# Cross-attention with a gated output on one core: bias dots and their bounce moved up, x cast moved ahead on ScalarE

**Trace summary.** How to read it: one execution, slowest core, us unless ns; L and a number is a source line. 1 busy time by engine, 2 the same in 40 slices (tenths; PEclk the granted TensorE clock), 3 DMA queues, 4 the chain that set the end, 5 groups by cost and what they waited for, 6 DMA issues and landing times.

```text
span 417.1 us, 7360 instructions
## 1 busy us (share of the span) xinstructions
PE 398.4 (96%) x2386; PEld 364.0 (87%) x2386; DVE 315.5 (76%) x645; ACT 231.2 (55%) x587; POOL 142.3 (34%) x118
## 2 busy tenths in 40 slices
PE   7999999999974999999999999999999999999993
PEld 4889986888854999999999999999999999999991
DVE  4686556564511689989989889899899898898975
ACT  5644243234303567667576676675675766766652
POOL 0005034536646334333333324334243242342200
PEclk9999999999995999999999999999999999999996
DMA  7993542568687368879788786888878788697311
GB/s 262 397 406 126 148 136 109 196 220 281 216 303 244 130 205 241 233 244 235 217 237 230 242 251 214 233 234 237 225 229 225 235 257 219 225 229 253 124 76 75
DMA packets 42601, 91.79 MB, mean 220 GB/s; under 512 B 4574, under 2 KB 4574, under 8 KB 41924
## 3 DMA queue, kind: packets, MB, share of 16 engines
q1 hardware_dynamic: 41236, 88.59, 68.3%
q10 hardware_dynamic: 1152, 2.10, 1.5%
q0 software_dynamic: 176, 0.64, 0.5%
HBM read 64.30 MB, written 27.01 MB: 219 GB/s over the span
## 4 chain that ended last, share of the span: by engine, by line
PE 85%; DMA 4%; ACT 3%; DVE 3%; POOL 2%; issue 2%; ACTq 0%; DVEq 0%
PE psum L415 49%; PE psum L335 16%; PE psum L441 4%; PE psum L442 4%; PE psum L447 3%; PE psum L448 3%; PE psum L358 3%; PE psum L427 2%; DMA sb_row<-sb_dram 2%; DMA sb_dram<-sb_c 1%; DMA wkT_raw<-in_wkT 1%; POOL v_st L798 1%; POOL wg L798 1%; POOL xT L798 1%; ACT vT L484 1%
## 5 line engine op out<-in xcount | busy, mean ns | idle before, releaser
L415 PE MATMUL psum<-ws,xT 128*128 128x296 f32 x1536 | 229.8, 304 | 0.0
L415 PEld LDWEIGHTS psum<-ws,xT 128*128 128x128 f32 x1536 | 220.7, 190 | 5.7
L798 POOL TENSOR_TENSOR xT<-x_raw,xT 128x512 fp32r<-128x512 f32 x64 | 83.1, 1300 | 169.5 <-ACT xT L603 169.5
L775 DVE SCALAR_TENSOR_TENSOR out_sb<-prod_sb,out_factor,x_rows 128x512 f32<-128x512 f32 x64 | 105.0, 1640 | 0.3 <-issue 0.3
L595 ACT ACTIVATE tanh_sb<-gx 128x512 f32<-128x512 f32 x64 | 40.5, 632 | 90.9 <-DVE gx L757 90.9
L765 DVE SCALAR_TENSOR_TENSOR prod_sb<-tanh_sb,psum 128x512 f32<-128x512 f32 x64 | 44.0, 687 | 28.1 <-ACT tanh_sb L595 28.1
L757 DVE SCALAR_TENSOR_TENSOR gx<-psum,rinv,gx 128x512 f32<-128x512 f32 x64 | 47.3, 740 | 5.9 <-PE psum L442 5.9
L562 ACT ACTIVATE gx<-psum 128x512 f32<-128x512 f32 x64 | 38.3, 598 | 13.6 <-DVE sc L733 11.7
L603 ACT ACTIVATE xT<-x_raw 128x512 fp32r<-128x512 f32 x60 | 37.8, 632 | 1.5
L441 PE MATMUL psum<-v_ext,wT 128*128 128x512 f32 x64 | 29.1, 455 | 2.2 <-ACT wT L584 2.0
L335 PE MATMUL psum<-wg,vT 128*128 128x512 f32 (+1 forms) x120 | 29.6, 394 | 1.0 <-DVE vT L629 0.9
(11 more groups left out here) (77 smaller groups left out, 433.3 us busy)
## 6 DMA issues: line engine op xcount, KB each, us to landing
x_rows<-in_x SPq DMA_DIRECT2D x32, 512.0 KB, 6.7
out_y<-out_sb SPq DMA_DIRECT2D x64, 256.0 KB, 4.7
x_raw<-in_xT SPq DMA_DIRECT2D x60, 256.0 KB, 6.0
v_ext<-v_dram SPq DMA_DIRECT2D x32, 308.0 KB
v_dram<-v_st SPq DMA_DIRECT2D x18, 512.0 KB, 3.3
v_ext<-v_dram SPq DMA_DIRECT2D x16, 204.0 KB
ctxT_raw<-in_ctxT SPq DMA_DIRECT2D x4, 624.0 KB, 10.7
ctx_rows<-in_ctx SPq DMA_DIRECT2D x4, 616.0 KB
```

The costliest lines, as they stand in the source:

```text
L415: last = pe.matmul(ps[:, h, 0:HN], xT[b % 2][:, s, c, q], ws[b % 2][:, m, c, h, :], start=(c == 0 and (s, m) == PRODUCTS[0]), stop=(c == C ...
L775: dve.scalar_tensor_tensor(out_sb[:, t, :], prod_sb[:, n % 2, :], out_factor[:, t:t + 1], x_rows[b % 2][:, t, :], ALU.mult, ALU.add).then_ ...
L798: pool.tensor_tensor(dst, src, f32(hi_), ALU.subtract).then_inc(made, 1)
```

**Timings so far.**

| | us |
|---|---|
| median of 3 runs | 418.3 (418.06 to 418.54) |
| the profiled execution | 418.89 |
| its span | 417.1 |
| busy: PE 398.4, DVE 315.5, ACT 231.2, POOL 142.3 | |

**Task.**

```python
qp = q @ Wq + bq                                   # q = x, (16, 512, 512)
kp = k @ Wk + bk                                   # k = v = context, (16, 77, 512)
vp = v @ Wv + bv
w = jnp.einsum('bqd,bkd->bqk', qp, kp) * scale     # scale = 1 / sqrt(512)
w = jax.nn.softmax(w, axis=-1)
x = jnp.einsum('bqk,bkd->bqd', w, vp)
gate = jnp.concatenate((qp, x), axis=-1) @ Wg + bg
x = x * mask[..., None]
x = x * jax.nn.sigmoid(gate)
return x + q0                                      # q0 = q
```

**Patch.** It has four parts; none adds or removes arithmetic.
- `ctx_dot`: two dots in iteration 1, three in 2 to 5, two in 6, none later; `sb_c` is made at the end of iteration 6 instead of 9.
- The bounce goes from POOL's queue to SP's: store in iteration 7 ahead of the second load of x rows, load in iteration 9 ahead of `load_vext(0)`.
- ACT: `split_x` goes from the end of an iteration to behind `exps`, ahead of `tanh_tile` and `high_probs`.
- For the last tile (n = 64) `high_probs` goes ahead of `tanh_tile` on ACT, and `low_probs` ahead of `product` on DVE.

PE's order is the same. In the changed kernel lines 37 and up are moved down; L603 is L612 there, L595 is L604, L775 is L787.

```diff
--- before.py
+++ after.py
@@ -37,6 +37,9 @@
 
 
 SB_ORDER = [12, 13, 14, 15] + list(range(12))
+
+
+SB_TILE = 6
 
 PRODUCTS = [(HI, HI), (HI, LO), (LO, HI)]
 
@@ -289,6 +292,10 @@
             for k in range(KT):
                 if k == KT - 1:
                     sync.wait_ge(job_done, J["v", KT - 1] + 1)
+
+                    sync.wait_ge(sb_out, 16)
+                    sync.dma_start(sb_row[:, :, :, :].rearrange("p h k b -> p (h k b)"),
+                                   sb_dram.rearrange("(a k) b -> a (k b)", a=1).broadcast_to([P, KEYS])).then_inc(sb_in, 16)
                     wait_stored(2)
                     load_vext(0)
                 store_v(k)
@@ -303,6 +310,8 @@
                     sync.wait_ge(dots_made, DOT["sb", 7] + 1)
                     load_rows(0, 0)
                 if k == 7:
+                    sync.wait_ge(sb_made, 1)
+                    sync.dma_start(sb_dram, sb_c[:, :]).then_inc(sb_out, 16)
                     load_rows(0, 1)
             store_vg(KT - 1)
             load_vext(1)
@@ -609,14 +618,16 @@
                 elif n == NT:
                     exps(n - 1)
                     x_part(n - 1)
-                if n >= 2:
-                    tanh_tile(n - 2)
-                if n <= NT:
-                    high_probs(n - 1)
                 if n == 1:
                     split_x(0)
                 if n < NT - T:
                     split_x(n)
+                if n == NT:
+                    high_probs(n - 1)
+                if n >= 2:
+                    tanh_tile(n - 2)
+                if n < NT:
+                    high_probs(n - 1)
 
         @block.vector
         def _(dve):
@@ -690,6 +701,7 @@
                     dve.tensor_tensor(btot_c[:, :], gb_c[:, :], bg_c[:, :], ALU.add).then_inc(btot_made, 1)
                     dve.wait_ge(mask_in, 16)
                     dve.tensor_scalar(half_mask[:, :], mask_c[:, :], 0.5, None, ALU.mult).then_inc(half_made, 1)
+            dots_of = [[], SB_ORDER[0:2]] + [SB_ORDER[i:i + 3] for i in range(2, B, 3)] + [[]] * (KT - SB_TILE)
             for k in range(KT + 1):
                 if k >= 1:
                     n = KROWS[k - 1]
@@ -698,12 +710,12 @@
                 if k == 1:
                     for c in range(0, C, 2):
                         lo(wg2[:, LO, c], wg2_raw[:, c], wg2[:, HI, c], wg2_hi, c + 1, wg2_lo[0])
-                if 1 <= k <= B // 2:
-                    ctx_dot(SB_ORDER[2 * k - 2])
+                for b in dots_of[k][:1]:
+                    ctx_dot(b)
                 if 1 <= k < KT:
                     add_bv(k)
-                if 1 <= k <= B // 2:
-                    ctx_dot(SB_ORDER[2 * k - 1])
+                for b in dots_of[k][1:]:
+                    ctx_dot(b)
                 if k >= 1:
                     n = KROWS[k - 1]
                     if k == 1:
@@ -716,7 +728,7 @@
                         dve.wait_ge(vg_lo, k - 1)
                     dve.wait_ge(job_done, J["vg", k - 1] + 1)
                     dve.tensor_tensor(vg_f[0:n, :], bank[bank_of(J["vg", k - 1])][0:n, :], btot_row[0:n, :], ALU.add).then_inc(job_drained, 1)
-                if k == KT - 1:
+                if k == SB_TILE:
                     dve.wait_ge(dots_made, DOT["sb", SB_ORDER[-1]] + 1)
                     dve.memset(sb_c[:, :], 0.0).then_inc(sb_filled, 1)
                     dve.wait_ge(sb_filled, 1)
@@ -787,9 +799,11 @@
                     gate(n - 2)
                 if n <= NT:
                     row_factors(n - 1)
+                if n == NT:
+                    low_probs(n - 1)
                 if 2 <= n <= NT + 1:
                     product(n - 2)
-                if n <= NT:
+                if n < NT:
                     low_probs(n - 1)
 
         @block.gpsimd
@@ -837,18 +851,10 @@
                     place_mt(0)
                 if k in (7, 8):
                     xT_lo_of(0, range((k - 7) * C // 2, (k - 6) * C // 2))
-                if k == KT:
-
-                    pool.wait_ge(sb_out, 16)
-                    pool.dma_start(sb_row[:, :, :, :].rearrange("p h k b -> p (h k b)"),
-                                   sb_dram.rearrange("(a k) b -> a (k b)", a=1).broadcast_to([P, KEYS])).then_inc(sb_in, 16)
                 if k >= 1:
                     n = KROWS[k - 1]
                     pool.wait_ge(vg_hi, k)
                     lo(v_st[(k - 1) % 2][0:n, LO, D:2 * D], vg_f[0:n, :], v_st[(k - 1) % 2][0:n, HI, D:2 * D], vg_lo)
-                if k == KT - 1:
-                    pool.wait_ge(sb_made, 1)
-                    pool.dma_start(sb_dram, sb_c[:, :]).then_inc(sb_out, 16)
             pool.wait_ge(job_done, NJ)
             pool.memset(f32(ws[1][:, :, :, :, 0:HK + 1]), 0.0).then_inc(ws_cleared, 1)
             for s in range(2):
```

**Predicted.** PE was bound by a stall plus slow clock (11.1 us), then by DVE's 4.407 us per tile. Gains 2.7 + 3.6 + 0.6, less 0.2, make 6.7: 418.89 to 412.2 profiled, median 411.6, range 405.0 to 416.5.

**Outcome.** The kernel now needs 1.0% less time.

The changed kernel takes **414.5 us** (median of 4 runs, 413.57 to 414.9), the kernel before 418.4 on the same chip (4 runs): a ratio of 0.9898, interval 0.9871 to 0.9925. The forecast was 411.6, between 405.0 and 416.5. The change is faster, by 3.9 us (1.0%) instead of 6.7, and its time is that of the rival "the clock falls once more" (414.7).

A forecast was written before the change was run, and what follows sets the result against it.

The forecast's parts named there:

- the clock falls once more: Rival, main loop at tile 3: the clock drops again, the start gives -0.6 us, median 414.7; chance 0.15.
- the stall and its bounce: Start of main loop: with sb_c bounced sooner, PE's 8.3 us wait for the exponentials goes; sb_row lands at 119.9.
- what is late next: Attends of tiles 0 and 3: v_ext lands at 129, x chunk at 144.5; of 11.1 us only 2.7 arrive.
- leaves no second idle: Start of main loop: PE idles from 125.4 to 129, the slow stretch costs nothing more, no later idle; gain 2.7 us.
- The bound of the prediction: Lower bound of the start's gain, -0.6 us: PE's wait before tile 3's attend drops the clock again, costing 2.77.
- Nothing ahead of it in the queue gets less: SP queue: the first x chunk of batch 2 still lands at 144.5, 10.2 us after its issue in the profile before.
- the cast, 3.6: Tiles 16 to 60: with the x cast behind the exponentials, out_sb runs free, period 4.407 becomes 4.326; 3.6 us gained.
- the tail, 0.6: Last tile: attend about 1.0 us sooner, tanh some 0.35 later; gain between 0.3 and 1.0, taken as 0.6 us.
- The queue is not late: Rival, start of main loop: v_ext and x land in time with PE, gain 11.1 there, 403.0 us; chance 0.17.
- DVE stays the limit: Rival, main loop: another two-input DVE instruction is held instead of out_sb, 3.6 us missing, 415.2; chance 0.08.
- Slower: Rival, batch 2: ACT waits for every x chunk, delaying attends; four chunks at 2.1 us, 420.0; chance 0.08.
- at most 0.4 x 4: Value loop, iterations 2 to 5: a third dot held by POOL makes DVE 0.4 us late each, at most four times.

The follow-up runs named there:

- e7: The changed kernel with v_ext loads cut at multiples of 16 rows, dots spread over seven value tiles, and early tiles reordered on ACT and DVE: 406.05 us, ratio 0.9704.
- e6: The changed kernel with SP's wait for all value stores moved behind the first x chunk of batch 2: 413.51 us, ratio 0.9888.
- e2: The kernel before with only the x cast (split_x) moved behind the exponentials: 414.65 us, ratio 0.9883.
- e1_bounce: The kernel before with only the dots, the bias and its bounce moved, ACT and DVE in their old order: 415.35 us, ratio 0.9897.
- e5: The kernel before with only each v_ext load cut into a multiple of 16 rows and a rest: 417.02 us, ratio 0.9961.
- e4: The changed kernel with each v_ext load cut into a multiple of 16 rows and a rest, same bytes: 406.47 us, ratio 0.9697.
- e3: The changed kernel with the x cast in its old place for the first 8 tiles: 410.94 us, ratio 0.9802.

**Why the prediction was wrong in size.**

**Right: the stall and its bounce.** The wait for the exponentials went, as forecast. PE went from its 30 products (119.08 + 4.27) into the turn of tile 0 with no idle time between, so `sb_row` was in time, but barely: issued at 112.25 it took 9.3 us and not 7.14, and landed at 121.6, where the prediction had 119.9 and needed 121.05; PE itself was 0.57 later. In e7, where PE was as early as before, it was late by 0.5.

**Right: what is late next.** `v_ext` and then the first x chunk of batch 2, in this order. The attend of tile 0 started at 130.50 (forecast: landing at 129), ACT waited for x, and the gain at the start was cut short there.

**Wrong: "leaves no second idle".** This is the step that failed. The prediction wrote that PE idles first near 125.4, that "the slow stretch then lies where DMA is the limit, costs nothing more, and leaves no second idle. Hence 2.7". The first half held: the slow stretch from 130 to 134 lay ahead of the wait for x and cost nothing, and in e6 a longer one cost nothing either. The second did not follow from it. The clock was back by 134, PE ran three tiles at full speed, came to the attend of tile 3 at 145.3 and waited 2.84 us; the clock fell again, and that slow stretch lay behind the last wait, where nothing hid it.

Two sizes add up to the miss: the attend at 148.10 instead of 146.7, 1.4 us, because x landed at 145.9 and not at 144.5 (12.15 us from its issue, against 10.2); and 1.3 us for the second fall (e6). 2.7 - 1.4 - 1.3 = 0.0, and measured were -0.1. The fall cost 1.3 us, not the 2.77 of before that the prediction's bound had taken over. The bound of the prediction named this case (-0.6), and the forecast dropped it; the rival "the clock falls once more" is this mechanism at its place. "Nothing ahead of it in the queue gets less", and so it lands as before, was too kind: it landed later, though issued 0.6 sooner. What made it later was not isolated, but it is not the bounce's new place alone: in e2, which has the old one, the cast starts at 145.00, and the chunk took 11.6 us from its issue at 133.3. Nor do the 0.2 us for the two SP issues show in it: the chunk was issued sooner, not later.

**Right: the cast, 3.6.** Measured 3.6 in the change and in e2. `out_factor` took the place of `out_sb` beside POOL and grew from 0.16 to 0.50 us in most tiles, hidden, as forecast. The prediction had it by the rule of the Trainium skill (SBUF, "Who interferes with whom"), that a DVE instruction with two SBUF inputs contends with one of GpSimd that reads SBUF; the trace agrees, for operands of one element per partition too.

**Right by accident: the tail, 0.6.** Measured 0.5, but not by the sum's steps. Rows of the last tile, first of the change, then of e1_bounce, whose tail is ordered as before:

```profile
405.79 0.47 PE L450 MATMUL psum<-v_ext,wT 128*128 128x512 f32 x1 [0.83 <-ACT wT L593]
...
407.69 0.75 DVE L769 SCALAR_TENSOR_TENSOR gx<-psum,rinv,gx 128x512 f32<-128x512 f32 x1
```

```profile
407.89 0.47 PE L450 MATMUL psum<-v_ext,wT 128*128 128x512 f32 x1 [1.95 <-ACT wT L593]
...
408.63 0.75 DVE L767 SCALAR_TENSOR_TENSOR gx<-psum,rinv,gx 128x512 f32<-128x512 f32 x1 [0.19 <-PE psum L451]
```

From the last turn (404.63; 405.61 in e1) the first gate product starts 1.16 instead of 2.28 us later: 1.1 sooner, as forecast (1.0). But the last gate on DVE starts 3.06 against 3.02 later, since `product` and `out_sb` of the tile before now stand ahead of it: by itself the new order gained nothing. The 0.5 us are the clock's. The window of before at the end of its last tile has it at the lower level:

```profile
410.00:412.00 2.00, 1.57 (x4) 1.16 (x4) 1.33 (x4) 0.00 (x0) 0.00 (x0) 0.56 0.06 26
```

In that profiled execution the attend of the last tile took 0.76 us, in the change, e1, e2 and e5 it took 0.47, and all seven kernels take 8.4 to 8.5 us from the last turn to the end, with the old tail (e1, e2, e5) or the new. So 0.5 us of the profile of before was a fall of the clock, behind an idle time of 1.95 us that e1, e2 and e5 have too, without the fall. At most the edit, which leaves 0.83 of this idle time, makes such a fall rarer; that wasn't tried.

**The rivals.** "The queue is not late" would have needed even engines; e4 made them even and reached 406.5, 3.5 above its 403.0, with held dots and 2.2 us of waiting for a store as what was then late. "DVE stays the limit" fell with the 4.326 us per tile. "Slower" asked for four late chunks; one was late.

**What to carry to other kernels.**

When a stall that covered the late transfers goes, read off what is next in the same queue, and don't put new work that waits for that queue ahead of the critical engine's work: the same cast cost 4.0 us in the early tiles (e3 against the change, by the ratios) and gained 3.6 in the others. Where DMA is late at a mean share of 0.6 to 0.8, look at the row counts of the transfers before their bytes. Give an engine that can be held up (here DVE, beside POOL) new work only where its idle time covers the held duration, and not only the free one. Count a slow stretch of the clock only where no wait follows it; and look for it in the profile of before at the end as well as at the start, for such a row is not the kernel's work.

**What the runs showed that was not expected.**

- **Cutting DMAs into more pieces made them sooner.** 10 loads of `v_ext` instead of 5, the same bytes: the wait for them went from 4.4 us to none (e4).
- **A one-element operation held for 2.9 us.** `out_factor` of tile 0 (128x1) takes 0.16 us free and took 2.91 beside POOL's copies of `ws`, 3.74 us for two; it held `low_probs` behind it. In e7, behind `low_probs`, it took 1.06 and held nothing (e7).
- **Dots were held in the value loop too, and how many differs between executions.** The third dot of iteration 2 starts behind POOL's subtraction (70.46) and takes 1.82 us instead of 0.69:

```profile
70.47 1.82 DVE L645 CUSTOM_DVE_ANT_0 dot_tmp<-ctx_rows,u_row 77x512 f32<-77x512 f32 x1
```

  It stood ahead of `vg_f`, which came 0.7 us later than before in this iteration (72.23 against 71.51, the dot held until 72.2), and PE lost some 0.4 us. In iteration 3 of the same execution the third dot (76.85) and POOL's subtraction (76.84) started together, and POOL's was the one that grew, to 1.84 us. The five traces with this order of dots have one held third dot in the change and e3, two in e6, four in e1 and e4, and PE's 30 products start at 119.1, 119.2, 119.6, 120.6 and 120.3; with two dots per iteration (before, e2, e5) they start at 118.5 to 118.9, and in e7, which holds none, at 118.7. The prediction's "at most 0.4 x 4" was this case. The wait for `v_ext` hid this in the change; in e1 `v_ext` came later too, and it was not hidden.
- **The same slow stretch differs in length.** Behind stalls of 8.3, 8.5 and 7.0 us the next turn came after 7.10, 5.89 and 6.10 us, where 4.33 is the period at full clock: 1.6 to 2.8 us for the same event in three executions. The clock fell behind idle times of 4.44 and 2.84 us and not behind one of 1.21; behind 1.95 at the last tile it fell once in four profiles.
